# Graph network layer in fp32, one core: a prologue with tile 0's edge loads before the flag, counts in the table, and two tiles turned by TensorE

### What does this kernel compute?

```python
h = jnp.maximum(_layernorm(x), 0.0)
agg = segment_sum(edge_attr, dst, N)
counts = segment_sum(ones(E), dst, N)
agg = agg / jnp.maximum(counts, 1.0)[:, None]
combined = concatenate([agg, h], axis=1)
out = x + relu(combined @ W1 + b1) @ W2 + b2
```

### Which lines change?

- The positions of all windows are written as integers by VectorE straight from PSUM; GpSimd's conversion is gone.
- The queue loads tile 0's edges and table entries once the positions are there, and reads the flag afterwards. On the general path they are loaded again.
- The table holds the edge count; VectorE takes the reciprocal of the loaded counts for each tile, into a new tile `share`, and GpSimd's scaling waits for it.
- ScalarE converts the targets to float; tile 0's statistics stand ahead of the positions on VectorE; the flag is formed later.
- TensorE also turns tile 1, and HT_hi and HT_lo have two buffers each. Layer 1 of tile 0 takes its products in three groups by operand.
- Tile 2's x goes into HQ[1], and the load is issued ahead of the positions; the order of queue, residual input and layernorm for tiles 0 to 3 is rearranged to match.

```diff
+        share = [sb(f"share{b}", [P, SUB]) for b in range(2)]
...
+        HT_hi = [sb(f"HT_hi{b}", [P, CD, TILE], F32R) for b in range(2)]
+        HT_lo = [sb(f"HT_lo{b}", [P, CD, TILE], F32R) for b in range(2)]
...
+        def rows_of(t, b):
+
+            if isinstance(t, int) and t == 2:
+                return HQ[1][:].rearrange("p (j q) f -> p j (q f)", j=SUB)
+            return X[b][:]
+
         def turned(t, c):
 
-            return P2[c][:] if isinstance(t, int) and t == 0 else HT[:, c, :]
+            return P2[c][:] if isinstance(t, int) and t < 2 else HT[:, c, :]
...
-            def search_windows(b):
...
+            def first_windows(b):
+
+                s = starts(start_i[0:1, 0:SUB], CAP)
+                for k in (0, 1):
+                    sp.dma_start(ER[b][:, k, :], edge_attr[bass.ds(s[k], P), :]).then_inc(s_win[b], 16)
+                sp.wait_ge(s_target, 1)
+                sp.wait_ge(s_table, 1)
+                into = table_dram.rearrange("(p r) o -> p r o", p=EP)
+                for rows in (slice(0, EVEN), slice(EVEN, EP)):
+                    sp.dma_start(into[rows, :, :], table[rows, :, :]).then_inc(s_tabled, 16)
+                for k in (2, 3):
+                    sp.dma_start(ER[b][:, k, :], edge_attr[bass.ds(s[k], P), :]).then_inc(s_win[b], 16)
+                sp.wait_ge(s_tabled, 32)
+                for k in range(SUB):
+                    sp.dma_start(DT[b][:, k, :], table_dram[bass.ds(s[k], P), :]).then_inc(s_win[b], 16)
+
+            def first_again(b):
+
+                with sp.If(flag[0] != 0):
...
+            load_x(2, 0)
             sp.wait_ge(s_starti, 1)
+            first_windows(0)
             sp.wait_ge(s_start, 1)
             flag.append(sp.value_load(flag_i[0:1, 0:1], min_val=0, max_val=1 << 20))
-            search_windows(0)
+            first_again(0)
             load_windows(1, 1)
-            move(1, 1)
+            load_windows(2, 0)
+            load_windows(3, 1)
             load_x(3, 1)
-            load_windows(2, 0)
             move(2, 0)
-            load_windows(3, 1)
             store(0, 0)
+            load_windows(4, 0)
             load_x(4, 0)
-            load_windows(4, 0)
             move(3, 1)
             store(1, 1)
...
+                pool.wait_ge(s_share, t + 1)
                 past(pool, s_elo, t - 1)
-                pool.tensor_tensor(ES[b][:], ER[b][:], DT[b][:, :, 1:2].to_broadcast([P, SUB, DE]),
+                pool.tensor_tensor(ES[b][:], ER[b][:], share[b][:].unsqueeze(2).to_broadcast([P, SUB, DE]),
...
-            pool.wait_ge(s_dst, 32)
-            pool.wait_ge(s_dstw, 64)
-            pool.tensor_copy(dst_f[:], dst_w[:]).then_inc(s_target, 1)
-            pool.wait_ge(s_target, 1)
-            pool.tensor_tensor(rise[:], dst_f[:, 1:WIDE], dst_f[:, 0:WIDE - 1], ALU.subtract).then_inc(s_rise, 1)
-            pool.tensor_copy(table[:, :, 0], dst_f[:, HALO:HALO + ER_]).then_inc(s_target, 1)
-            pool.wait_ge(s_b2, 16)
-            pool.wait_ge(s_x[0], 16)
-            pool.wait_ge(s_target, 2)
-            residual_in(0, 0)
-            pool.wait_ge(s_xb, 1)
-            pool.wait_ge(s_first, 1)
-            pool.tensor_copy(start_i[:], start_f[:]).then_inc(s_starti, 1)
...
+            pool.wait_ge(s_turned, 3)
+            pool.tensor_tensor(rise[:], dst_f[:, 1:WIDE], dst_f[:, 0:WIDE - 1], ALU.subtract).then_inc(s_rise, 1)
+            pool.tensor_copy(table[:, :, 0], dst_f[:, HALO:HALO + ER_]).then_inc(s_target, 1)
             norm(0, 0)
+            pool.wait_ge(s_table, 1)
             pool.wait_ge(s_whi, 1)
             pool.tensor_tensor(w1_lo[:], w1_raw[:], w1_hi[:], ALU.subtract).then_inc(s_wlo, 1)
             pool.wait_ge(s_whi, 3)
-            pool.wait_ge(s_wlo, 1)
-            pool.tensor_tensor(wb_lo[0:DE, :], wa_raw[0:DE, :], wa_hi[0:DE, :], ALU.subtract).then_inc(s_wblo, 1)
-            pool.wait_ge(s_wblo, 1)
-            pool.tensor_tensor(wb_lo[96:P, :], b1_raw[96:P, :], b1_hi[96:P, :], ALU.subtract).then_inc(s_wblo, 1)
-            pool.wait_ge(s_wblo, 2)
+            pool.tensor_tensor(wb_lo[:], ab_raw[:], ab_hi[:], ALU.subtract).then_inc(s_wblo, 1)
             norm(1, 1)
...
-            pool.wait_ge(s_whi, 5)
+            pool.wait_ge(s_whi, 4)
             pool.tensor_tensor(w2_both[:, :, 1, :], w2_raw[:], w2_both[:, :, 0, :], ALU.subtract).then_inc(s_wlo, 1)
-            residual_in(1, 1)
+            norm(2, 0)
             edges_scaled(1, 1)
             edges_low(1, 1)
+            pool.wait_ge(s_oh, 2 * SUB)
+            pool.wait_ge(s_b2, 16)
+            residual_in(0, 0)
+            residual_in(1, 1)
             edges_scaled(2, 0)
             edges_low(2, 0)
...
+            act.wait_ge(s_dst, 32)
+            act.activation(dst_f[:, HALO:HALO + ER_], dst_w[:, HALO:HALO + ER_], ACT.Copy).then_inc(s_turned, 1)
+            act.wait_ge(s_dstw, 64)
+            for cols in (slice(0, HALO), slice(HALO + ER_, WIDE)):
+                act.activation(dst_f[:, cols], dst_w[:, cols], ACT.Copy).then_inc(s_turned, 1)
             act.wait_ge(s_rise, 1)
             act.activation(alike[:, 1:WIDE], rise[:], ACT.Relu, bias=ones_f[0:EP, :], scale=-1.0).then_inc(s_alike, 1)
             act.wait_ge(s_w[0], 16 * QN)
             act.activation(w1_hi[:], w1_raw[:], ACT.Copy).then_inc(s_whi, 1)
+            found = PS[:].rearrange("p a b -> p (a b)")
+            act.wait_ge(s_found, 1)
+            act.wait_ge(s_starti, 1)
+            act.activation(rank_f[:], found[0:1, 0:KS * TILES], ACT.Copy).then_inc(s_ranks, 1)
             act.wait_ge(s_w[1], 32)
             act.activation(wa_hi[:], wa_raw[:], ACT.Copy).then_inc(s_whi, 1)
-            act.wait_ge(s_w[2], 32)
-            act.activation(b1_hi[DE:P, :], b1_raw[DE:P, :], ACT.Copy).then_inc(s_whi, 1)
-            act.activation(wb_lo[64:96, :], b1_raw[64:96, :], ACT.Copy).then_inc(s_whi, 1)
             layernorm(0, 0)
-            transposed_high(0)
+            act.wait_ge(s_w[2], 48)
+            act.activation(ab_hi[:], ab_raw[:], ACT.Copy).then_inc(s_whi, 1)
+            transposed_high(0, 0)
             act.wait_ge(s_w[3], 32)
             act.activation(w2_both[:, :, 0, :], w2_raw[:], ACT.Copy).then_inc(s_whi, 1)
+            act.wait_ge(s_wblo, 1)
+            act.activation(wb_lo[DE:DE + QP, :], ab_raw[DE:DE + QP, :], ACT.Copy).then_inc(s_whi, 1)
             layernorm(1, 1)
             edges_high(0, 0)
             means_high(0)
+            transposed_high(1, 1)
             hidden_high(0)
             edges_high(1, 1)
             layernorm(2, 0)
-            transposed_high(1)
             means_high(1)
             edges_high(2, 0)
             hidden_high(1)
...
+                past(dve, s_es, t - 1)
+                dve.reciprocal(share[b][:], DT[b][:, :, 1]).then_inc(s_share, 1)
...
+            stat(0, 0, range(SUB))
+            aggregate(0, 0)
             found = PS[:].rearrange("p a b -> p (a b)")
             dve.wait_ge(s_found, 1)
-            dve.tensor_scalar(start_f[:], found[0:1, 0:KS * TILES], float(GR), float(CAP), ALU.mult,
-                              ALU.min).then_inc(s_first, 1)
-            dve.tensor_scalar(end_f[:], found[0:1, 0:KS * TILES].rearrange("p (t k) -> p t k", k=KS)[:, :, 1:KS],
-                              float(GR), float(E - GR), ALU.mult, ALU.min).then_inc(s_srch, 1)
-            dve.wait_ge(s_first, 1)
-            dve.wait_ge(s_srch, 3)
-            dve.tensor_tensor(reach[:], end_f[:], start_f[:].rearrange("p (t k) -> p t k", k=KS)[:, :, 0:SUB],
-                              ALU.subtract).then_inc(s_srch, 1)
-            dve.wait_ge(s_srch, 4)
-            dve.tensor_reduce(longest[:], reach[:].rearrange("p t k -> p (t k)"), AX_X, ALU.max).then_inc(s_srch, 1)
-            dve.wait_ge(s_srch, 5)
-            dve.wait_ge(s_fallen, 1)
-            dve.scalar_tensor_tensor(out=flag_i[:], in0=longest[:], scalar=float(P - GR), in1=PA[0:1, 0:1],
-                                     op0=ALU.is_gt, op1=ALU.add).then_inc(s_start, 1)
-            stat(0, 0, range(SUB))
-            aggregate(0, 0)
+            dve.tensor_scalar(start_i[:], found[0:1, 0:KS * TILES], float(GR), float(CAP), ALU.mult,
+                              ALU.min).then_inc(s_starti, 1)
...
-            dve.scalar_tensor_tensor(out=total[:], in0=ahead[:, HALO:HALO + ER_], scalar=1.0,
-                                     in1=behind[:, HALO:HALO + ER_], op0=ALU.add, op1=ALU.add).then_inc(s_runs, 1)
-            dve.wait_ge(s_runs, 3)
-            dve.reciprocal(table[:, :, 1], total[:]).then_inc(s_table, 1)
+            dve.scalar_tensor_tensor(out=table[:, :, 1], in0=ahead[:, HALO:HALO + ER_], scalar=1.0,
+                                     in1=behind[:, HALO:HALO + ER_], op0=ALU.add, op1=ALU.add).then_inc(s_table, 1)
+            dve.tensor_reduce(least[:], rise[:, HALO:HALO + ER_], AX_X, ALU.min).then_inc(s_srch, 1)
+            dve.wait_ge(s_srch, 2)
```

(171 more changed lines are left out.)

8 lines of the change are left out of this document (removed).

### Where does the old version spend its time?

How to read it: one execution, slowest core, us unless ns; L and a number is a source line. 1 busy time by engine, 2 the same in 40 slices (tenths; PEclk the granted TensorE clock), 3 DMA queues, 4 the chain that set the end, 5 groups by cost and what they waited for, 6 DMA issues and landing times.

```text
span 1350.0 us, 29143 instructions
## 1 busy us (share of the span) xinstructions
PE 1325.3 (98%) x6968; PEld 1119.1 (83%) x6968; DVE 1209.5 (90%) x3059; ACT 695.8 (52%) x1281; POOL 542.3 (40%) x710
## 2 busy tenths in 40 slices
PE   4999999999999999999999999999999999999999
PEld 2788888888888888888888888888888888888887
DVE  5898999899999999999999999999999899989997
ACT  3554545454545454545454545454545455555553
POOL 6434343434343434343434343434343434343431
PEclk9999999999999999999999999999999999999999
DMA  4455454545454545454545454545454555555542
GB/s 112 107 135 133 120 134 119 136 118 138 116 142 111 143 111 147 109 144 109 144 111 142 113 141 113 141 115 139 116 137 117 137 118 135 119 134 121 132 110 77
DMA packets 422724, 168.59 MB, mean 125 GB/s; under 512 B 321188, under 2 KB 422326, under 8 KB 422712
## 3 DMA queue, kind: packets, MB, share of 16 engines
q1 hardware_dynamic: 421720, 167.28, 50.7%
q10 hardware_dynamic: 992, 1.18, 0.3%
HBM read 66.12 MB, written 51.40 MB: 87 GB/s over the span
## 4 chain that ended last, share of the span: by engine, by line
PE 95%; SPq 2%; POOL 1%; DMA 1%; issue 1%; DVE 1%; ACT 0%; POOLq 0%; DVEq 0%
PE P L920 26%; PE P L922 13%; PE P L897 13%; PE P L899 13%; PE P L898 13%; PE P L906 6%; PE P L907 6%; PE PA L886 1%; PE PA L885 1%; DMA dst_w<-in_dst_dram 0%; SPq L313 0%; PE PA L881 0%; SPq L301 0%; SPq L314 0%; SPq L275 0%
## 5 line engine op out<-in xcount | busy, mean ns | idle before, releaser
L920 PE MATMUL P<-w_both,H_hi 128*128 128x512 f32 x1564 | 557.6, 398 | 0.5 <-DVE H_lo L725 0.5
L603 ACT ACTIVATE H_hi<-P 128x512 fp32r<-128x512 f32 x392 | 233.6, 596 | 503.6 <-PE P L907 503.6
L922 PE MATMUL P<-w_both,H_lo 128*128 128x256 f32 x1564 | 440.6, 282 | 0.0
L920 PEld LDWEIGHTS P<-w_both,H_hi 128*128 128x128 f32 x1564 | 295.0, 189 | 72.5 <-DVE H_lo L725 1.0
L725 DVE SCALAR_TENSOR_TENSOR H_lo<-P,H_hi 128x512 fp32r<-128x512 f32 x392 | 266.4, 680 | 82.6 <-ACT H_hi L603 79.6
L897 PE MATMUL P<-HT_hi,w_hi 128*128 128x512 f32 (+1 forms) x784 | 312.8, 399 | 1.9 <-ACT w_both L617 1.9
L899 PE MATMUL P<-HT_hi,w_lo 128*128 128x512 f32 (+1 forms) x784 | 308.5, 393 | 0.0
L898 PE MATMUL P<-HT_lo,w_hi 128*128 128x512 f32 (+1 forms) x784 | 306.2, 391 | 0.0
L443 POOL TENSOR_TENSOR XB<-X,b_row 128x1024 f32<-128x1024 f32 x98 | 237.8, 2427 | 169.0 <-DVE O L739 165.7
L922 PEld LDWEIGHTS P<-w_both,H_lo 128*128 128x128 f32 x1564 | 294.0, 188 | 3.8
L437 POOL TENSOR_TENSOR E_both<-ES,E_both 128x256 fp32r<-128x256 f32 x98 | 73.0, 745 | 401.2 <-ACT E_both L583 401.2
(11 more groups left out here) (77 smaller groups left out, 1157.7 us busy)
## 6 DMA issues: line engine op xcount, KB each, us to landing
HQ<-HN SPq DMA_DIRECT2D x388, 128.0 KB, 3.2
out_dram<-O SPq DMA_DIRECT2D x97, 512.0 KB, 3.3
X<-in_x_dram SPq DMA_DIRECT2D x96, 512.0 KB, 3.4
ER<-in_edge_attr_dram SPq DMA_DIRECT2D x392, 32.0 KB, 1.7
DT<-table_dram SPq DMA_DIRECT2D x392, 1.0 KB, 1.7
X<-in_x_dram ACTq DMA_DIRECT2D x1, 512.0 KB, 5.5
w_raw<-in_L_gnn_W_dram ACTq DMA_DIRECT2D x4, 128.0 KB, 5.2
w_raw<-in_L_gnn_W_dram SPq DMA_DIRECT2D x2, 256.0 KB, 3.9
```

The source lines that it names most:

```text
L603: act.activation(H1_hi[:, m, nodes(t)], bank(m)[:, nodes(t)], ACT.Relu).then_inc(s_1hi, 1)
L920: pe.matmul(out_bank(j)[some, :], H1_hi[:, m, rows], w2_both[:, m, :, :].rearrange("p a d -> p (a d)"), start=(m == 0), stop=False)
L922: last = pe.matmul(out_bank(j)[some, 0:D], H1_lo[:, m, rows], w2_both[:, m, 0, :], start=False, stop=(m == CH - 1))
```

### How long did it take before?

| what | value |
|---|---|
| time, median of 3 runs | 1351.27 us (1351.22 to 1351.97) |
| profiled execution, own time | 1351.55 us |
| profiled execution, span | 1350.0 us |
| TensorE matmuls, busy | 1325.3 us, 98% |
| VectorE, busy | 1209.5 us, 90% |
| ScalarE, busy | 695.8 us, 52% |
| GpSimd, busy | 542.3 us, 40% |
| mean DMA rate | 125 GB/s |

### What happened to the run time?

Change in run time: -0.35%.

| what | before | after | after, timed again |
|---|---|---|---|
| time, median | 1351.6 us (6 runs) | 1346.91 us (6 runs, 1345.52 to 1347.69) | 1345.97 us (5 runs, 1345.29 to 1347.43) |
| ratio to before, 95% interval | | 0.9965 (0.9955 to 0.9975) | 0.9961 (0.9947 to 0.9976) |
| profiled execution: time, span | 1351.55, 1350.0 us | 1346.03, 1344.4 us | 1344.0 us span |

The changed kernel is 4.7 us faster, 0.35%, and 5.7 us faster where it was timed again, against 1351.69 us of the kernel before in the same session. The forecast was 7.0 us, 1344.3 us, with a range that holds the measured time.

A forecast was written before the change was run, and what follows sets the result against it. TensorE was taken to bound the kernel from tile 1's first layer 1 matmul on; starting 6.4 us earlier, plus half of 1.2 us of later waits, gave 1351.3 - 7.0 = 1344.3 us, range 1341.0 to 1347.3.

The forecast's parts named there:

- the edges' chain: Second chain to tile 1's start: tile 0's edge ends read 6.6 us earlier, layer 1 means near 29 instead of 35.36.
- the first chain: Tile 0's statistics start 5.5 us earlier than 15.51, so the first layer 1 matmul starts near 18.5 instead of 25.09.
- tile 1 would start near 38.5: On TensorE, the dense stretch begins with tile 1's first layer 1 matmul, 6.4 us earlier than 44.95.
- first layer 1 matmul near 18.5: Tile 0 on TensorE: instead of 25.09, needing only the high half, estimated at 1 to 1.5 us more.
- flag near 20.5: On VectorE, the flag comes later in the order, at about 20.5 us, while edges load before it.
- ends of tile 0's edges near 22.5: Read behind the flag's branch, near 22.5 instead of 29.11, 6.6 us earlier.
- means near 29: Layer 1 means on TensorE, 6.25 us behind the ends before, start near 29 instead of 35.36.
- The half microsecond for the reciprocal: Between means and tile 1: about 0.5 us added, scaling waiting for the reciprocal behind the hidden layer's low halves on VectorE.
- 9.6 + 0.5: From layer 1 means to tile 1: the old 9.6 us stay, plus about 0.5 us for the reciprocal.
- The later waits may give back half of 1.2 us: TensorE after 60 us: two waits for VectorE, 1.2 us together, of which half may be regained.

### Why was the prediction right, and where it was too high?

The changed kernel took 1346.91 us and, timed again, 1345.97 us, against 1351.6 before; 1344.3 was forecast.

**The main cause.** TensorE's dense stretch begins earlier: tile 1 starts at 37.1 (38.3 in a second record) instead of 44.95 us, and every tile of the loop takes 13.45 us in both kernels. Two chains lead to that start: tile 0's statistics, which lead to its first layer 1 matmul, and tile 0's edge loads, which lead to its edge means. The full gain needs both to be earlier. With the flag put back ahead of tile 0's edge loads the kernel took 1354.3 us and tile 1 started at 46.38, so the edges' chain alone can hold TensorE. With tile 0's statistics put back behind the positions and the edge counts it took 1348.69 us and tile 1 started at 41.01. That edit delayed both chains by 3.3 us, since the flag waits for tile 0's low half on VectorE, so it prices the statistics' place and does not show the first chain by itself. What tile 1's turning by TensorE brings by itself was not tried.

**Where the dense stretch begins.** The prediction said tile 1 would start near 38.5, and that it bounds the kernel from there: right, by 0.2 us in the second record and 1.4 in the first. Its steps came close as well: first layer 1 matmul near 18.5 (18.76), flag near 20.5 (19.85), ends of tile 0's edges near 22.5 (21.63), means near 29 (27.70). Statistics moved from 15.51 to 9.92 us. The ends follow the flag, as the prediction had it: from the start of the flag's instruction to the ends it is 1.78 us in the changed kernel, in its repeat and with the statistics late. The trace puts the last wait down to the table's entries, but these were issued by 19.0 us and land in 1.7.

**The half microsecond for the reciprocal, and the stretch from the means to tile 1.** Half a microsecond was added because the scaling of tile 1's edges now waits for the reciprocal of their counts on VectorE. TensorE's wait for tile 1's edge means is 0.44 us in the changed kernel, as forecast. The whole stretch took 9.41 us where 9.6 + 0.5 was forecast. This fits partly by luck: before, it held matmuls at half pace (from 36.5 to 39.5 us, 0.43 us from one of 512 columns to the next instead of 0.23), some 1.6 us more than at full pace, which the forecast took over unseen. They are gone, and short waits for the hidden layer's halves and for the edge means stand in their place.

**The step that failed** is what comes behind tile 1: "The later waits may give back half of 1.2 us", a gain of 0.6. The old waits, 1.2 us, both in tile 2, did go: tile 2 takes 13.44 us instead of 15.13, 1.7 us less. But a larger one came in tile 1: 1.72 us for a low half, and 1.5 us of matmuls at half pace behind it, so that tile 1 took 16.95 us instead of 13.56. Net the changed kernel loses 1.7 us between tile 1 and tile 3 where 0.6 was to be gained. In the repeat, with the later start and a wait of 0.69 us, it gains 0.1 us there. Another 0.5 us (0.75 in the repeat) goes at the end, where a late move holds VectorE for 0.8 us and TensorE for 0.33. So in the first record two misses offset each other in part: the start came 1.4 us better than forecast, all behind it 2.8 us worse.

**The mechanism of that stall.** The prediction had no term for the loads behind tile 1. Tile 3's x went out at 37.36 us before, 7.6 us ahead of tile 1's start. The change put the windows of tiles 2 and 3, the loads of their edges, ahead of it in SyncE's queue, which issues nearly all loads and stores, and it went out at 40.83, 3.7 us behind tile 1's start. One tile's windows hold the queue for 4.0 us of issues and 2.4 to 2.7 us before them in which the positions are read; those of tiles 1 to 3 fill 23.5 to 40.5 us almost alone. The load lands at 45.9, VectorE's statistics wait for it, and the low half stands behind them. Taking the low half ahead of the statistics took the wait away without touching the queue: 1345.56 us, which is not clear of the repeat's 1345.97.

**Why putting the load forward did not help.** With that load and tile 2's move, the transfers that turn it, ahead of tile 3's windows, tile 1 was free (13.53 us), but tile 2 waited 3.39 us for tile 4's load: 1349.15 us. With tile 4's load forward as well, tile 3's move came late and the wait was 4.99 us: 1350.66 us. In both the queue stood idle, 5.1 and 4.6 us, because the load put forward had to wait for GpSimd's residual sum of tile 1, which ended at 39.5 us. Tile 4's load then went out 5.1 us late, at 56.97 instead of 51.85, and in the other run tile 3's move 4.2 us late. In the changed kernel that sum ended at 38.4 us and the load could go out 2.4 us earlier than it did. So the queue's issue time holds it for 2.4 us and GpSimd's order is next. A residual sum of tile 1 taken earlier, together with the load put forward, was not tried, and neither was a second queue; whether they end the stall stays open.

The Trainium skill, "Perfetto Trace Analysis", section "DMA Optimizations", says that where generating descriptors on the issuing engine and not the transfer is the limit, spreading DMAs over the engines that can issue them may help. The trace agrees that the issuing queue held tile 3's load in the changed kernel, by 2.4 us, with 24 issues of 0.33 us for three tiles' windows ahead of it. The Trainium skill, "DMA: Bandwidth & Descriptors", section "Issuing engines are not separate DMA queues", adds that this saves only the sequencer's time, which is usually small beside the transfer; here the trace has 6.6 us of queue for one tile's windows, whose single transfers land in 1.8 us, and the measurement decides.

**The size.** The stall also explains why an earlier start is worth less than it measures: with tile 1 at 37.11, 38.29 and 41.01 us, tile 3 started at 67.50, 66.89 and 70.24 us. The first 1.2 us were worth nothing, since TensorE went on at 48.43 and at 48.58 in the two records of the same kernel.

### What carries over to other kernels?

When a prologue is shortened in front of a dense stretch, follow every producer for two or three tiles beyond the point where the dense stretch begins: the transfers that had slack by the old schedule may be the next limit, and the gain ends there. An engine that waits for a load in program order passes that wait to all that stands behind it, so a short operation on the critical path belongs ahead of one that can wait on a transfer. A queue that works in order does the same: before a transfer is put forward, see what it must wait for, and when that comes.

### What did the runs show of the hardware?

- A wait on TensorE can cost about twice its length. After a wait of 1.72 us it ran on, from 49.65 to 53.2 us, at the lower level (0.64 us for a pair of matmuls instead of 0.35; mean grant 0.65 from 48.4 to 53.3 us). Waits of 3.39 and 4.99 us made their tile 6.9 and 7.8 us longer. After 0.7 us of waiting in the repeat no such stretch followed.
- The first layer 1 matmuls ran at the lower level in all records of kernels with the change (3.64 to 3.75 us for 8), and the stretch was longer in some: the next 8 took 2.08 us in the first record of the changed kernel and 3.11 us in the second. That is 0.8 of the 1.2 us between the two starts of tile 1; the rest was there at the first layer 1 matmul (18.76 and 19.22 us). The granted clock row reads 1.00 for 15 to 25 us in the first record, though the pace was half up to 22.3 us, and 0.50 in the second; the pace of the matmuls is the surer sign.
- The transfers of the loop became slower without more bytes. The queue row of the changed kernel, and three of its landing times:

```profile
q1 hardware_dynamic: 419688, 166.89, 66.8%
...
out_dram<-O SPq DMA_DIRECT2D x97, 512.0 KB, 4.6
HQ<-HN SPq DMA_DIRECT2D x384, 128.0 KB, 4.1
X<-in_x_dram SPq DMA_DIRECT2D x95, 512.0 KB, 4.3
```

Before, the share was 50.7%, and the landings took 3.3, 3.2 and 3.4 us, at the same spacing of issues within a tile. All six other records of kernels with the change read 66.1 to 66.5%. TensorE does not wait for it in the loop. The cause was not looked for and stays open; the change also gives many buffers another place.
